# Norm and projection of a vision block: values read first in the vector engine's step, second parts one step later, loads further ahead, rings of three and five

### What does this kernel compute?

```python
def _layernorm(x, axis=-1, eps=1e-05):
    m = jnp.mean(x, axis=axis, keepdims=True)
    v = jnp.var(x, axis=axis, keepdims=True)
    return (x - m) / jnp.sqrt(v + eps)
...
h = _layernorm(h + _L0_ffn_ref(h, ...), axis=-1)
...
qkv = x @ W_qkv + b_qkv                      # in _L1_attn_ref, x is h
qkv = qkv.reshape(B_, Nn, 3, NUM_HEADS, C // NUM_HEADS)
qkv = jnp.transpose(qkv, (2, 0, 3, 1, 4))
q, k, v = (qkv[0] * SCALE, qkv[1], qkv[2])
```

### What was edited?

In VectorE's step the copy of ps_v moves from behind the remainder and the peak to the front, ahead of a2, and takes the unit n-4 in place of n-5. ScalarE writes the second parts of unit n-5 in place of n-4. The rings of qk and rest grow from two to three buffers, that of parts from four to five. On the sync queue the store of q and the values of unit n-9, in place of n-6, follows the load of unit n.

```diff
-        RX, RW, RP = 4, 3, 4
+        RX, RW, RP, RQ = 4, 3, 5, 3
...
-        qk, rest = m.sb("qk", [2 * C, 2, 2, CH]), m.sb("rest", [2 * C, 2, 2, CH])
+        qk, rest = m.sb("qk", [2 * C, RQ, 2, CH]), m.sb("rest", [2 * C, RQ, 2, CH])
...
-            for n in range(N + 6):
+            for n in range(N + 9):
...
-                if n >= 6:
-                    i, j = divmod(n - 6, NJ)
-                    store(sp, n - 6, 0, q_out)
+                if n >= 9:
+                    i, j = divmod(n - 9, NJ)
+                    store(sp, n - 9, 0, q_out)
...
-                    rests.wait_free(act, u, 2)
-                    act.wait_ge(peaks, max(u - 1, 0))
+                    rests.wait_free(act, u, RQ)
+                    act.wait_ge(peaks, max(u - RQ + 1, 0))
...
-                if 4 <= n < N + 4:
-                    u = n - 4
+                if n >= 5:
+                    u = n - 5
                     rests.wait(act, u)
...
             for n in range(2, N + 6):
+                if 4 <= n < N + 4:
+                    u = n - 4
+                    i, j = divmod(u, NJ)
+                    v_mm.wait(dve, u)
...
+                    for s in range(2):
+                        last = dve.tensor_copy(v[:, i, s, :, full[0]:full[-1] + 1, 0:HD],
+                                               ps_v[:, s, 0:C * len(full)].rearrange("p (t h d) -> p h t d", h=HEADS, d=HD))
...
+                    last.then_inc(v_done.sem, 1)
                 if n < N + 2:
                     u = n - 2
...
-                        seconds.wait_free(dve, u, 2)
-                        thirds.wait_free(dve, u, 2)
+                        seconds.wait_free(dve, u, RQ)
+                        thirds.wait_free(dve, u, RQ)
...
-                        v_mm.wait(dve, u)
...
-                        for s in range(2):
-                            last = dve.tensor_copy(v[:, i, s, :, full[0]:full[-1] + 1, 0:HD],
-                                                   ps_v[:, s, 0:C * len(full)].rearrange("p (t h d) -> p h t d", h=HEADS, d=HD))
...
-                        last.then_inc(v_done.sem, 1)
```

More of the change, by code:

```diff
@@ L1487, in _ @@
                         sp.dma_start(x[C * s:C * s + C, n % RX, :], A["t2"][:, columns(n, s)]).then_inc(x_in[n % RX], 16)
-                if n >= 6:
-                    i, j = divmod(n - 6, NJ)
-                    store(sp, n - 6, 0, q_out)
+                if n >= 9:
+                    i, j = divmod(n - 9, NJ)
+                    store(sp, n - 9, 0, q_out)
                     for at, lo, hi in pieces:
                         if at == j:
-                            v_done.wait(sp, n - 6)
+                            v_done.wait(sp, n - 9)
                             for s in range(2):
@@ L1562, in _ @@
                     qk_mm.wait(act, u)
-                    rests.wait_free(act, u, 2)
-                    act.wait_ge(peaks, max(u - 1, 0))
-                    act.activation(qk[:, u % 2, :, :], ps_qk[:, :, 0:CH], ACT.Identity, bias=b[:],
+                    rests.wait_free(act, u, RQ)
+                    act.wait_ge(peaks, max(u - RQ + 1, 0))
+                    act.activation(qk[:, u % RQ, :, :], ps_qk[:, :, 0:CH], ACT.Identity, bias=b[:],
                                    scale=sc[:]).then_inc(qks.sem, 1)
@@ L1569, in _ @@
                         act.wait_ge(o[u % RP], 32 * (u // RP))
-                    act.activation(parts[:, u % RP, :, 0, :], qk[:, u % 2, :, :], ACT.Copy).then_inc(firsts.sem, 1)
-                if 4 <= n < N + 4:
-                    u = n - 4
+                    act.activation(parts[:, u % RP, :, 0, :], qk[:, u % RQ, :, :], ACT.Copy).then_inc(firsts.sem, 1)
+                if n >= 5:
+                    u = n - 5
                     rests.wait(act, u)
-                    act.activation(parts[:, u % RP, :, 1, :], rest[:, u % 2, :, :], ACT.Copy).then_inc(seconds.sem, 1)
+                    act.activation(parts[:, u % RP, :, 1, :], rest[:, u % RQ, :, :], ACT.Copy).then_inc(seconds.sem, 1)
         @block.vector
@@ L1583, in _ @@
             for n in range(2, N + 6):
+                if 4 <= n < N + 4:
+                    u = n - 4
+                    i, j = divmod(u, NJ)
+                    v_mm.wait(dve, u)
+                    if j == 0:
+                        dve.wait_ge(v_filled, 6 * (i + 1))
+                    full = [t for t in tiles_of[j] if t < NKT - 1]
+                    for s in range(2):
+                        last = dve.tensor_copy(v[:, i, s, :, full[0]:full[-1] + 1, 0:HD],
+                                               ps_v[:, s, 0:C * len(full)].rearrange("p (t h d) -> p h t d", h=HEADS, d=HD))
+                    if len(full) < len(tiles_of[j]):
+                        at = C * len(full)
+                        last = dve.tensor_copy(v[0:last_rows, i, :, :, NKT - 1, 0:HD],
+                                               ps_v[0:last_rows, :, at:at + C].rearrange("p s (h d) -> p s h d", h=HEADS))
+                    last.then_inc(v_done.sem, 1)
                 if n < N + 2:
@@ L1595, in _ @@
                         firsts.wait(dve, u)
-                        seconds.wait_free(dve, u, 2)
-                        thirds.wait_free(dve, u, 2)
-                        dve.tensor_tensor(rest[:, u % 2, :, :], qk[:, u % 2, :, :], parts[:, u % RP, :, 0, :],
+                        seconds.wait_free(dve, u, RQ)
+                        thirds.wait_free(dve, u, RQ)
+                        dve.tensor_tensor(rest[:, u % RQ, :, :], qk[:, u % RQ, :, :], parts[:, u % RP, :, 0, :],
                                           ALU.subtract).then_inc(rests.sem, 1)
-                        dve.tensor_reduce(now[:, u:u + 1], qk[:, u % 2, :, :].rearrange("p s t -> p (s t)"), AX_X, ALU.max,
+                        dve.tensor_reduce(now[:, u:u + 1], qk[:, u % RQ, :, :].rearrange("p s t -> p (s t)"), AX_X, ALU.max,
                                           apply_absolute_value=True).then_inc(peaks, 1)
-                        v_mm.wait(dve, u)
-                        if j == 0:
-                            dve.wait_ge(v_filled, 6 * (i + 1))
-                        full = [t for t in tiles_of[j] if t < NKT - 1]
-                        for s in range(2):
-                            last = dve.tensor_copy(v[:, i, s, :, full[0]:full[-1] + 1, 0:HD],
-                                                   ps_v[:, s, 0:C * len(full)].rearrange("p (t h d) -> p h t d", h=HEADS, d=HD))
[L1609 to L1612, removed]
-                        last.then_inc(v_done.sem, 1)
                     if n >= 6:
@@ L1616, in _ @@
                         seconds.wait(dve, u)
-                        dve.tensor_tensor(parts[:, u % RP, :, 2, :], rest[:, u % 2, :, :], parts[:, u % RP, :, 1, :],
+                        dve.tensor_tensor(parts[:, u % RP, :, 2, :], rest[:, u % RQ, :, :], parts[:, u % RP, :, 1, :],
                                           ALU.subtract).then_inc(thirds.sem, 1)
```

### Where does the old version spend its time?

The page is one execution under the profiler, slowest core; times in us unless marked ns, Lnnn a source line. Parts: engine busy times, 40 slices in busy tenths (PEclk is TensorE's granted clock), DMA queues, the critical chain, the costliest instruction groups (busy, mean ns, idle before and its releaser), DMA issues. The chain is left out here.

```text
span 5251.4 us, 87349 instructions
## 1 busy us (share of the span) xinstructions
PE 4126.8 (79%) x24000; PEld 1258.1 (24%) x24000; DVE 3885.0 (74%) x4475; ACT 3108.8 (59%) x6262; POOL 1939.9 (37%) x1916
## 2 busy tenths in 40 slices
PE   4957577777777765986399999999999999999657
PEld 1223111111111122442022222222222222222222
DVE  2458799999999941663688888888888888887124
ACT  2457455555555546214077777777777777787434
POOL 0022699999999931002011111111111111111131
PEclk9978666676666677996599999999999999999888
DMA  5247211111111031004411111111111111110342
GB/s 115 86 151 237 77 43 37 34 43 43 42 43 40 31 80 45 21 19 113 100 46 47 46 40 38 44 47 47 47 42 37 42 47 47 45 45 21 93 121 55
DMA packets 205338, 315.08 MB, mean 60 GB/s; under 512 B 77760, under 2 KB 168746, under 8 KB 204394
## 3 DMA queue, kind: packets, MB, share of 16 engines
q1 hardware_dynamic: 149254, 215.90, 14.6%
q0 software_dynamic: 53280, 93.29, 6.4%
q10 hardware_dynamic: 2372, 0.60, 0.1%
HBM read 200.38 MB, written 108.34 MB: 59 GB/s over the span
## 5 line engine op out<-in xcount | busy, mean ns | idle before, releaser
L1912 DVE TENSOR_REDUCE sb_att_pm<-att_ps_m 128x2 f32<-128x784 f32 (+10 forms) x1920 | 1873.9, 1027 | 388.0 <-PE att_ps_m L1871 330.5
L1894 ACT ACTIVATE sb_att_prob<-att_ps_s 128x448 f32<-128x448 f32 (+5 forms) x3744 | 1701.1, 535 | 595.0 <-PE att_ps_s L1842 515.2
L1937 POOL DMA_DIRECT2D mid_att<-sb_att_o x896 | 448.2, 501 | 1959.2 <-ACT sb_att_o L1901 1830.8
L1842 PE MATMUL att_ps_s<-sb_att_qb,sb_att_kb 64*128 64x448 bf16 (+5 forms) x3744 | 926.5, 355 | 135.6 <-ACT sb_att_prob L1894 55.5
L1857 PE MATMUL att_ps_o<-sb_att_prob,sb_att_vh 128*32 128x448 f32 (+5 forms) x7488 | 1002.8, 541 | 0.0
L914 DVE TENSOR_TENSOR_SCAN sb_scan_h<-scan_ps_dt,sb_scan_last,sb_scan_drive 128x448 f32<-128x448 f32 x896 | 963.8, 1131 | 0.6 <-ACT scan_ps_dt L878 0.6
L946 POOL TENSOR_TENSOR sb_scan_ch<-sb_scan_h,sb_scan_mid 128x896 f32<-128x896 f32 x448 | 920.0, 2074 | 0.4
L878 ACT ACTIVATE scan_ps_dt<-scan_ps_dt,sb_scan_a_neg 128x448 f32<-128x448 f32 x896 | 506.8, 604 | 568.0 <-PE scan_ps_dt L852 567.7
L1871 PE MATMUL att_ps_m<-sb_att_kb,sb_att_qb 64*128 64x392 bf16 (+10 forms) x3840 | 618.9, 353 | 151.3 <-DVE sb_att_pm L1912 84.8
L852 PE MATMUL scan_ps_dt<-sb_scan_dtq,sb_scan_sel 96*128 96x448 bf16 x896 | 349.9, 486 | 231.2 <-DVE sb_scan_h L914 230.4
L1842 PEld LDWEIGHTS att_ps_s<-sb_att_qb,sb_att_kb 64*128 64x128 bf16 x3744 | 275.9, 93 | 981.8 <-ACT sb_att_prob L1894 869.1
(11 more groups left out here) (270 smaller groups left out, 3639.8 us busy)
## 6 DMA issues: line engine op xcount, KB each, us to landing
sb_att_qb<-mid_q_rows SPq DMA_DIRECT2D x768, 49.0 KB
sb_scan_mid<-mid_mamba SPq DMA_DIRECT2D x28, 896.0 KB
mid_mamba<-sb_inp_res POOLq DMA_DIRECT2D x28, 672.0 KB, 6.1
mid_dt_parts<-sb_inp_parts POOLq DMA_DIRECT2D x28, 672.0 KB, 6.4
sb_att_kb<-mid_k_rows SPq DMA_DIRECT2D x128, 147.0 KB
mid_att<-sb_att_o POOLq DMA_DIRECT2D x896, 15.8 KB, 2.1
sb_norm_o<-mid_att SPq DMA_DIRECT2D x84, 168.0 KB
sb_att_kb<-mid_k_rows SPq DMA_DIRECT2D x128, 98.0 KB
```

The lines of the kernel that those rows point to most:

```text
L1842: mult = pe.matmul(ps_s[s][:, live:CH], kb2[rows, p, k0:k0 + KT], qb2[rows, p, q0 + live:q0 + CH], start=True, stop=lo >= hi)
L1894: act.activation(prob[:, s, kt % 4, live:CH], ps_s[slot(p, tile, NT, NS)[0]][:, live:CH], ACT.Exp).then_inc(exps.sem, 1)
L1912: dve.tensor_reduce(pm[:, h, t, 2 * k:2 * k + 2], ps_m[s][:, :, 0:w], AX_X, ALU.max).then_inc(max_read.sem, 1)
L1937: pool.dma_start(A["att"][bass.ds(n * 4 + k, 1), :, c * CH:c * CH + CH].rearrange("g r t -> (g r) t"), o4[32 * k:32 * k + HD + 1, bank, :] ...
```

### How fast was the old version?

| what | value |
|---|---|
| time, median of 3 runs | 5259.49 us (5256.93 to 5262.06) |
| profiled execution | 5253.04 us, span 5251.4 us |
| first and last centering product of the stage start at | 2370.5 and 2476.0 us |
| last projection of values starts at | 2501.0 us |
| first instruction of the next stage | 2522.32 us |
| TensorE busy, 2395 to 2500 us | 68.72 of 105 us, granted clock 0.65 |
| VectorE, ScalarE busy, 2395 to 2500 us | 49.26, 49.76 us |
| TensorE waits for the copy of the values, 2395 to 2500 us | 29.7 us in 11 waits, and 2.9 us in one |
| TensorE waits for loads of x, 2395 to 2500 us | 3.6 us in 2 waits |
| DMA engines busy, 2395 to 2500 us | 0.53, at 127 GB/s |

### What was predicted before the run?

A ring of waits, no full engine, was taken as the bound: 14 us over some ten units, with most of 3.6 us of load waits some 17 us, minus 3 us in the drain, net 14 us: 5245.5 us, range 5236 to 5256.

### Did it help?

The edit saved 0.77% of the run time.

The kernel took 5219.08 us (median of 6 runs, 5208.74 to 5227.94) where the kernel before took 5258.48 us (6 runs, 5255.21 to 5263.63): a ratio of 0.9923, 95% interval 0.991 to 0.9935. That is 39.4 us less; 14 us less had been forecast.

The account below looks back on a forecast made before the run.

Parts of the forecast that it names:

- a ring and no engine set the pace: Steady units: waits through the single ps_v set 9.74 us between projections of values, TensorE idle for 2.91 us.
- The danger that the new ring: Strongest opposing case: lower clock, denser stores delaying loads, copy, a2 and products in series; no shorter round, longer drain, 5264 us.
- the new ring has one gap: After the values are projected, copy (about 0.7 us) then a2 (0.62 us) stand ahead of the next centering.
- TensorE's four products cost 6.9 us a unit: Products of 1.76, 1.65, 1.63 and 1.87 us; with copy, a2 and handing over 8.3 us a unit, 1.4 us less.
- the loads would give some 3 us: Loads no longer behind the stores of unit n-6 take most of 3.6 us of waits along.
- the drain would take back 3 us: Stage end, behind the last third parts: same store bytes in less time, DMA already 0.90 busy, 3 us come back.

### Why the direction was right and the size was wrong

**The main cause.** The change took the stage from 151.8 to 104.9 us, 46.9 us, by shortening the ring of waits that paces each unit and, with the gap of 2.9 us in TensorE gone, by holding TensorE's clock at its upper level: granted clock 0.98 instead of 0.67, a unit 4.87 us (34.07 us for seven units) instead of 9.74. It took both the copy moved to the front and the loads of x issued ahead of the stores. Step by step, with what each run changed:

| kernel | stage, us | step |
|---|---|---|
| before | 151.8 | |
| loads ahead of the stores of three more units, longer rings, second parts later; copy where it was | 148.7 | -3.1 |
| the same, with eight filling products in TensorE's idle time | 131.6 | -17.1, the clock |
| the whole change: copy first, no filling | 104.9 | -26.7, the order at full clock |

The last step also takes away up to 7 us of filling that stood in the way in the last three units, so by this path it is between 17 and 24 us for the clock and between 20 and 27 us for the order. That is one way of sharing it out. Single units show the other, where the order comes first:

| one unit, us | mostly at the lower clock | at full clock |
|---|---|---|
| copy behind remainder and peak | 9.74 (kernel before) | 7.46 (kernel before, filled) |
| copy first | 8.05 (only the copy moved) | 5.01 (whole change) |

The order gives 1.7 us a unit at the lower clock and 2.5 at full clock, the clock 2.3 us with the old order and 3.0 with the new. Each makes the other worth more.

**That a ring and no engine set the pace** was right. It was: values, centering, variance, two ScalarE steps, a2, remainder, peak, copy, values. With the copy first, TensorE's wait of 2.9 us before the values is gone. The danger that the new ring, with copy, a2 and all four products in series, could be as long as the old one at a low clock did not show either: at the lower clock it took 8.05 us.

**That the new ring has one gap, copy and a2 ahead of the next centering, of 1.4 us** was right: the trace after has waits of 1.35 and 1.48 us there.

**That TensorE's four products cost 6.9 us a unit** is the step that failed. These were durations of the kernel before, taken at the lower clock, and the forecast kept them. At that clock the sum is about right, though the 1.76 us put down for the values is a duration, and from its start to the next product's it was 1.69: 8.3 us a unit were forecast, and with only the copy moved a unit whose centering, variance and q and k ran at a granted clock of 0.50 took 8.05 us. But the clock did not stay there, because the gap that helped to hold it down went with the change. At full clock the four take 3.5 us from start to start (1.0 for the values, then 0.83, 0.84 and 0.86), which with the gap of 1.48 us makes 5.01 us; seven units took 4.65 to 5.06 us each. A unit saved 4.9 us and not 1.4, and ten units saved about 49, where 14 had been put down. The forecast named the clock only as a danger, that it might fall; that it would rise was left out, although one unit at the start of the stage in the kernel before has the products at the upper clock:

```profile
2387.53 1.02 PE L1514 MATMUL qk_ps_cen<-sb_qk_x,sb_qk_center 128*128 128x448 f32 x2
2388.39 0.92 PE L1519 MATMUL qk_ps_var<-sb_qk_sq,sb_qk_mean 128*128 128x448 f32 x2
2389.23 1.02 PE L1527 MATMUL qk_ps_qk<-sb_qk_a,sb_qk_w 64*128 64x448 f32 x4
```

The Trainium skill, page "TensorE: Matmul & The Clock Gate", section "HAM oscillation — how this bites in real kernels", describes this pattern: a kernel in which TensorE waits for a transfer in every tile, so that its clock falls again each time and every tile starts at the lower one. This case agrees, with a wait for VectorE's copy in place of a transfer: putting products on constants into the wait, and changing nothing else, brought a centering product from 1.86 to 1.02 us and a unit from 9.74 to 7.46 us. The gap is not the whole rule, though. With only the copy and the loads changed, two units after 2409 us ran partly at the lower clock (6.66 and 6.72 us a unit, products up to 1.70 us), and no wait of TensorE since 2380 us had been longer than 1.54 us. Why the clock fell there stays open.

**That the loads would give some 3 us** fits what they gave with the copy left behind (3.1 us of stage, together with the longer rings and the later second parts, and a time ratio of 0.9995, not told apart from 1). It was wrong as a term of the sum. With the copy first and the loads where they were, the stage took 144.1 us, since TensorE then waited for x, 5.6 to 12.3 us at a time, behind the stores on the same queue; with the loads ahead as well it took 107.3. So the loads were worth 36.8 us once the copy stood first, and the copy 7.7 us without them. The waits of 3.6 us in the old trace say what they cost at the old pace.

**That the drain would take back 3 us** was near: it took 2.1 us. From the end of the last third part to the next stage it was 16.7 us before (2505.65 to 2522.32) and 18.8 after (2457.46 to 2476.23). It was set against a gain that was far too small.

**The rest of the way.** Of the 46.9 us the six timed runs show 39.4 in their medians. In the profiled execution, the slowest of the six, 19 us went in the last stage, which the change does not touch: there TensorE was busy without a break at a clock of 0.50 for some 50 us instead of 10. The same stretch was long (stores of the output over 47.4 us, not 33.0) in the kernel with everything but the copy first, and that execution was its slowest of ten (5266.83 us); the kernel before varies by 20 us too (5247.22 to 5267.34). With copy and loads alone, four runs all fell between 5207.33 and 5209.27 us, and the trace has the short stretch (33.1 us). So the long stretch comes and goes with and without the copy first, and no cost is shown to come from the change. Both kernels with the long stretch have the longer rings and the later second parts, but so has the kernel with filling products and the loads ahead, whose stretch was short (33.1 us); whether they make it more frequent is not shown. What decides when the clock rises there stays open.

The section "Identifying Performance Opportunities" of the Trainium skill's page "Perfetto Trace Analysis" says that the same gap repeated over a stretch can mean too few buffers. The gap of 2.9 us in each unit did go back to the single ps_v, but no buffer was added to it: moving its copy ahead of work that TensorE did not wait for closed that gap and left one of 1.4 us.

### What carries over to other kernels?

Where TensorE idles in every round, read the granted clock of that stretch before costing a change to the round: its products may be long because of the gap, as here, and a change that closes the gap is then to be costed with the products' durations at the upper clock as well, which the trace of the kernel before had here in one unit. A cheap test is to fill the gap with idle products on constants: if the round gets shorter, part of its time was clock. And go round the second ring, here the loads behind the stores, at the new pace: two waits that cover for each other can show little when either is removed alone, here 7.7 and 3.1 us of 44.5.

### What did the runs show of the hardware?

- Adding 112 small products to the kernel before made it 16.3 us faster (5238.65 against 5254.95 us). The profiled stage accounts for 9.9 us of that: its granted clock from 2400 to 2420 us went from 0.72 to 1.00.
- Waits of 2.9 to 3.6 us in each unit went with a granted clock of 0.67, waits of 1.3 to 1.7 us with 0.96 to 0.98 in two kernels; but single units at the lower clock stood behind such short waits too.
- TensorE busy for 10.00 of every 10 us did not bring its clock up at once: it stayed at 0.50 for some 50 us in the last stage of one execution and for some 10 us in another. The section "What's actually happening" of the Trainium skill's page "TensorE: Matmul & The Clock Gate" has activity release the lower clock; here full activity did so only late, and the measurement decides.
- The DMA engines kept up with a stage that moved 202 GB/s instead of 127, at a busy share of 0.77; TensorE did not wait for x in the steady part.
